# Neighbour-sum loads and result stores of the dense layers move from SyncE's DMA queue to ScalarE's

## The chip, the cores and the metric

The kernel is one program on one core of a Trainium2 chip. The metric is the device time of one execution in microseconds (us). The engines have names of their own in the profile: PE is TensorE's matmul, PEld its weight load, DVE is VectorE, ACT is ScalarE, POOL is GpSimd, SP is SyncE. SP computes nothing here: it waits on semaphores and starts DMA transfers. Each engine works its own program strictly in order, so a wait holds up everything that stands behind it on that engine.

## The reference

Two graph networks over 12500 nodes and 400000 edges, each with a residual and a layer norm behind it:

```
seg_sum, seg_max, cnt = segment sums/max/counts of edge_attr (400000 x 32) by src
h  = concat(seg_sum, seg_max, seg_mean, u)                    # 12500 x 97
x1 = layernorm(x + relu(h @ W1 + b1) @ W2 + b2)               # first network
# second network: two graph convolutions, edges src -> dst, self loops added
dis = 1/sqrt(deg);  conv(h, W, b) = dis * (sum over edges of dis*h[src] + dis*h) + b
out = layernorm(x1 + conv(relu(conv(x1, V1, c1)), V2, c2))
```

Only the two convolutions matter here. The kernel calls them layers q = 0 and q = 1. Both move 64 features per node over the edges; the dense product with V1 and V2 is done per node in the first layer.

## The kernel before

**Ahead of the layers.** The edges are ranked, scattered and scanned (to about 5070 us of the trace), and in that stage ACT also writes a table `counts`, which says for each block of 128 edge groups how many edges come from each of the 98 x 128 nodes. The first network's node work follows (to about 5262 us).

**A layer.** `neighbour_sums(q)` runs over 123 blocks. For a block b, SP's `counts_in` (L506) issues one small transfer, `dst_row`, and two large ones, the two halves z = 0, 1 of the block's counts, each 128 rows of 12544 bytes. The SBUF areas `half[h][z]` are double: the halves of block b+2 use the areas of block b, and SP waits (L513) until PE has finished with them (semaphore `r_half`). Ahead of `dst_row` it waits (L509) until DVE has built the two masks of block b-2 (semaphore `r_built`). PE's `block_sums` (L1018) multiplies 98 pairs of 128x128 by 128x192 per block, and then does two small products for the block before it, `run_sums` (L1009, L1010). DVE's `step(b)` builds the masks (L1493), adds the three parts (L1498) when PE is through with the block, and copies the sums of the block before (L1505). POOL scatters those to the DRAM table `summed[q]` (L615, semaphore `r_put`).

**Node work among the blocks.** From block LAG = 32 on, each seven blocks are a window s = 0 to 12, and after its block j = 0 to 6 something is done for the 7 x 128 nodes of that window (`blocks_with_nodes`, L395). The node work needs the neighbour sums of all blocks below the window, B = LAG + 7s. They come back from DRAM into SBUF `corr` in one load of 7 x 128 rows of 256 bytes. At j = 2, behind `step(B+2)`, DVE's `features` (L1402 to L1421) waits for this load (`m_corr`); in layer 0 PE turns the features at j = 3, multiplies at j = 4 and 5, and DVE forms the result at j = 6; in layer 1 DVE does the whole work, with a square root from ACT (L772), and writes `res`, which goes to `out`. A fourteenth window, LATE, stands behind the last block.

**The order of SP.** The load and the store stand in SP's own row of waits: at j = 2 it waits for the scatters (L524) and `m_cat` (L491) and issues the load (L492), at j = 4 of the next window it waits for the result (L497) and issues the store (L503). Counts of later blocks stand behind them.

Of the kernel before, what the change touches and what calls it, by code (L numbers as in the profile page):

```python
# [27 lines left out]
P = 128  # L28
N, E = 12500, 400000
COLS = E // P  # L30
W = -(-N // P)
NPAD = W * P
LASTROWS = N - (W - 1) * P
# [15 lines left out]
SW = 7  # L49
STEPS = W // SW  # L50
# [3 lines left out]
BLOCKS = -(-(COLS + N - 1) // P)  # L54
# [8 lines left out]
LAG = BLOCKS - (STEPS - 1) * SW  # L63
LATE = STEPS - 1
# [17 lines left out]
def rounds(eng, count, n, body):  # L82


    for k in range(n):
        body(k, k, 0)
    with eng.Fori(1, count // n) as i:
        for k in range(n):
            body(i * n + k, k, i)
    for k in range(count % n):  # L90
        body(count // n * n + k, k, count // n)


def paired(eng, count, body):
    rounds(eng, count, 2, body)


def build(nc, x, src, dst, attr, u, w1, b1, w2, b2, v1, c1, v2, c2, out):
    with ExitStack() as ctx:
# [3 lines left out]
        def pair(name, shape, dt=F32):  # L103
            return [sb(f"{name}{h}", shape, dt) for h in range(2)]

        def sem(name):
            return ctx.enter_context(nc.semaphore(name))

        def dram(name, shape):
            return nc.dram_tensor(name, shape, F32, kind="Internal").ap()  # L110
# [8 lines left out]
        summed = [dram(f"summed{k}", (NPAD, D)) for k in range(2)]  # L119

        def node_view(t):
            return t.rearrange("(w l) f -> l w f", l=P)
# [67 lines left out]
        def areas(at, n, step, *shape, dt=F32):  # L190
# [99 lines left out]
        corr = pair("corr", [P, SW, D])  # L290
# [77 lines left out]
        m_corr = [sem(f"m_corr{h}") for h in range(2)]  # L368
        m_link, m_cat, m_turned, m_copied, m_hid, m_relu, m_node, m_chain, m_var, m_root, m_done = (
            sem(n) for n in ("m_link", "m_cat", "m_turned", "m_copied", "m_hid", "m_relu", "m_node",  # L370
                             "m_chain", "m_var", "m_root", "m_done"))
        m_store = [sem(f"m_store{h}") for h in range(2)]
        r_in = [[sem(f"r_in{h}{z}") for z in range(2)] for h in range(2)]
        r_row = [sem(f"r_row{h}") for h in range(2)]
        r_half, r_built, r_added, r_run, r_kept, r_seen = (sem(n) for n in (
            "r_half", "r_built", "r_added", "r_run", "r_kept", "r_seen"))
        r_put = [sem(f"r_put{h}") for h in range(2)]
# [5 lines left out]
        B_HALF = [BLOCKS - BLOCKS // 2, BLOCKS // 2]  # L383
# [11 lines left out]
        def blocks_with_nodes(eng, step, piece):  # L395


            def seven(s, e, i):
                for j in range(SW):
                    step(s * SW + (LAG + j), (e + j) % 2)  # L400
                    piece(j, s, e, i)

            paired(eng, LAG, lambda b, h, i: step(b, h))
            paired(eng, LATE, seven)

        def at_end(g, count):
            return isinstance(g, int) and g == count - 1

        def at_start(g):
            return isinstance(g, int) and g < 2  # L410

        @block.sync
        def _(sp):
# [72 lines left out]
            def node_load(mode):  # L486
                table = (correction, summed[0], summed[1])[mode]

                def load(g, h, i):
                    if mode or not at_start(g):  # L490
                        sp.wait_ge(m_cat, mode * STEPS + g - 1)  # L491
                    sp.dma_start(corr[h][:, :, :],  # L492
                                 node_view(table)[:, bass.ds(g * SW, SW), :]).then_inc(m_corr[h], 16)
                return load

            def result_store(g, h, i):
                sp.wait_ge(m_done, 2 * STEPS + g + 1)  # L497
                if at_end(g, STEPS):
                    sp.dma_start(out[g * SW * P:(W - 1) * P, :].rearrange("(w l) f -> l w f", l=P),
                                 res[h][:, 0:SW - 1, :]).then_inc(m_store[h], 16)  # L500
                    sp.dma_start(out[(W - 1) * P:N, :], res[h][0:LASTROWS, SW - 1, :]).then_inc(m_store[h], 16)
                else:
                    sp.dma_start(out[0:(W - 1) * P, :].rearrange("(w l) f -> l w f", l=P)[  # L503
                        :, bass.ds(g * SW, SW), :], res[h][:, :, :]).then_inc(m_store[h], 16)

            def counts_in(q, b, h):  # L506
                early = 2 * (b == 0) if at_start(b) else 0
                if q or not at_start(b):
                    sp.wait_ge(r_built, b + (q * BLOCKS - 1 + early // 2))  # L509
                sp.dma_start(dst_row[h], dst_rows[bass.ds(b, 1), :].to_broadcast([P, P])).then_inc(r_row[h], 16)  # L510
                for z in range(2):
                    if q or not at_start(b):
                        sp.wait_ge(r_half, b * 2 + (2 * q * BLOCKS - 3 + early + z))  # L513
                    sp.dma_start(half[h][z].rearrange("p k i -> p (k i)"),
                                 counts[z][bass.ds(b * P, P), :]).then_inc(r_in[h][z], 16)

            def layer(q):
                load = node_load(q + 1)

                def nodes_in(j, s, e, i):  # L520
                    if j == 2:
                        for h in range(2):
                            n = (LAG + SW * e + 1 - h) // 2
                            sp.wait_ge(r_put[h], (s - e) * (8 * SW) + 16 * (q * B_HALF[h] + n))  # L524
                            sp.sem_inc(r_seen, 1)
                        load(s, e, i)
                    if j == 4 and q and not (isinstance(s, int) and s == 0):
                        result_store(s - 1, 1 - e, i)

                blocks_with_nodes(sp, lambda b, h: None if at_start(b) else counts_in(q, b, h), nodes_in)  # L530
                if not q:
                    for b in range(2):
                        counts_in(1, b, b)
                for h in range(2):
                    sp.wait_ge(r_put[h], 16 * (q + 1) * B_HALF[h])
                load(LATE, 1, LATE // 2)
                if q:
                    result_store(LATE - 1, 0, LATE // 2)
                    result_store(LATE, 1, LATE // 2)

            sp.wait_ge(k_scat, 16)
            paired(sp, STEPS, node_load(0))
# [4 lines left out]
            for q in range(2):  # L547
                layer(q)
# [73 lines left out]
        def _(act):  # L622
# [133 lines left out]
            def node_step(mode):  # L756
                F = D if mode else 3 * A
                bias = bcol[:, 3:4] if mode else bias0[:, 0:1]

                def features(g):  # L760
                    act.wait_ge(m_turned, g + (mode * STEPS + 1))
                    nc.scalar.copy(cat_t[0:F], ps_cat[0:F, :]).then_inc(m_copied, 1)  # L762

                def hidden(g):
                    act.wait_ge(m_hid, g + (mode * STEPS + 1))
                    for e in range(2):
                        op = nc.scalar.activation(hid[:, e * HALF:(e + 1) * HALF], ps_hid[e], ACT.Relu, bias=bias)
                    op.then_inc(m_relu, 1)

                def deviation(g):  # L770
                    act.wait_ge(m_var, g + (mode // 2 * STEPS + 1))
                    nc.scalar.activation(stat[:, 2, :], stat[:, 1, :], ACT.Sqrt).then_inc(m_root, 1)  # L772

                def body(g, h, i):
                    if mode == 0:
                        features(g + 1)
                        deviation(g)
                        hidden(g + 1)
                    elif mode == 1:
                        features(g)  # L780
                        hidden(g)
                    else:
                        deviation(g)

                if mode == 0:
                    features(0)
                    hidden(0)
                    paired(act, STEPS - 1, body)
                    deviation(STEPS - 1)
                else:  # L790
                    paired(act, STEPS, body)

            for mode in range(3):
                node_step(mode)
# [760 lines left out]
```

## Time and profile before

| | |
|---|---|
| median of 3 runs | 7601.82 us (7588.05 to 7611.21) |
| profiled execution | 7605.96 us |
| its span, first to last instruction | 7604.2 us |
| mean granted TensorE clock | 0.824 of full |
| PE, DVE, ACT, POOL busy | 69%, 64%, 41%, 47% of the span |
| DMA queue q1 (issued by SP) | 1038.86 MB, 40.3% of the 16 DMA engines |
| DMA queue q10 (issued by ACT) | 497.40 MB, 16.5% |
| the two layers, with what follows | 5262 to 7604 us |

The stages have different limits, so the whole-span shares say little. What is changed lies in the last 2340 us, and its rows are read per stage. In the layers q10 carries nothing before the change: all of its bytes are of earlier stages. A row of the timeline gives the start, the duration, the engine, the line, the operation, and in square brackets the idle time in front of it and what ended it.

### The profile page before, as it was taken

What the parts mean: (1) busy time and instruction counts of PE and PEld (TensorE: products, weight loads), DVE (VectorE), ACT (ScalarE), POOL (GpSimd) and SP (SyncE); (2) the same over time, 40 slices, a digit from 0 to 9 for tenths busy, and PEclk for the clock granted to TensorE, in tenths of its full rate; (3) what the DMA queues carried; (4) which work ended last, traced back from release to release, by engine and by line L of the source; (5) the groups of instructions that cost most, each with busy time, mean ns of one, the idle gap of its engine ahead of it and who ended that gap; (6) DMA issues with size and microseconds to landing.
All of it is one profiled execution on the core that took longest, in us unless ns stands there. A gap on an engine that the chain in (4) does not pass through costs nothing.

```text
span 7604.2 us, 193391 instructions
## 1 busy us (share of the span) xinstructions
PE 5240.1 (69%) x61826; PEld 4479.9 (59%) x61826; DVE 4850.4 (64%) x8324; ACT 3115.0 (41%) x10686; POOL 3567.8 (47%) x3602
## 2 busy tenths in 40 slices
PE   5666666666666666666666620018999988999998
PEld 4555545545555554545555410006999988999998
DVE  8998888888888888888888459986111111112222
ACT  5777767776767776777767410001000000000000
POOL 3567777777777777777777740013110100111101
PEclk7678888888888888888888555556999999999999
DMA  2135555555555555555555336654998888999998
GB/s 83 45 95 156 166 158 156 155 155 158 164 157 155 155 155 165 161 155 155 155 154 171 88 98 273 277 219 165 388 364 331 343 315 312 366 377 362 361 354 325
DMA packets 1169794, 1625.39 MB, mean 214 GB/s; under 512 B 966540, under 2 KB 1064659, under 8 KB 1070230
## 3 DMA queue, kind: packets, MB, share of 16 engines
q1 hardware_dynamic: 1014230, 1038.86, 40.3%
q10 hardware_dynamic: 37872, 497.40, 16.5%
q0 software_dynamic: 116944, 78.84, 4.1%
q8 instruction: 507, 8.31, 0.5%
q14 instruction: 241, 1.97, 0.1%
HBM read 1048.36 MB, written 567.95 MB: 213 GB/s over the span
## 4 chain that ended last, share of the span: by engine, by line
PE 32%; DMA 20%; DVE 15%; issue 14%; POOL 8%; ACT 7%; ACTq 2%; SPq 1%; DVEq 0%; POOLq 0%
PE ps L1018 21%; DVE arena L1339 7%; POOL by_src L584 6%; DMA arena<-in_edge_attr 6%; DMA arena<-counts 5%; DMA arena<-comb 4%; ACT arena L696 3%; DVE arena L1120 3%; PE ps L905 3%; DMA by_src<-arena,rank 3%; DVE arena L1130 3%; ACT arena L675 2%; PE ps L894 2%; DMA summed<-arena,dst_to 1%; PE ps L872 1%
## 5 line engine op out<-in xcount | busy, mean ns | idle before, releaser
L584 POOL DMA_INDIRECT by_src<-arena,rank x3125 | 3010.7, 963 | 1013.8 <-issue 851.3
L1120 DVE TENSOR_TENSOR arena<-ps,arena 128x1568 bf16<-128x1568 bf16 (+3 forms) x2490 | 2467.6, 1040 | 208.0 <-PE ps L905 207.0
L1018 PE MATMUL ps<-arena 128*128 128x192 bf16 x24108 | 2062.3, 248 | 110.7 <-issue 51.5
L1018 PEld LDWEIGHTS ps<-arena 128*128 128x128 bf16 x24108 | 2019.2, 99 | 133.2 <-issue 72.6
L696 ACT CAST arena<-ps 128x392 bf16<-128x392 f32 x3936 | 1845.3, 498 | 12.3 <-issue 2.3
L905 PE MATMUL ps<-arena 128*128 128x98 bf16 x15744 | 1466.3, 230 | 87.2 <-ACT arena L696 46.2
L894 PE MATMUL ps<-arena 128*128 128x98 bf16 x3125 | 733.8, 235 | 1102.8 <-ACT arena L675 1072.6
L615 POOL DMA_INDIRECT summed<-arena,dst_to x246 | 243.3, 989 | 2125.6 <-DVE arena L1505 2093.9
L1498 DVE TENSOR_REDUCE arena<-ps 128x64 f32<-128x192 f32 x246 | 88.0, 358 | 1801.2 <-PE ps L1018 1801.2
L894 PEld LDWEIGHTS ps<-arena 128*128 128x128 bf16 x3125 | 318.8, 102 | 1457.4 <-ACT arena L675 1406.7
L905 PEld LDWEIGHTS ps<-arena 128*128 128x128 bf16 x15744 | 1032.6, 110 | 206.6 <-ACT arena L696 137.5
L675 ACT ACTIVATE arena<-ps 128x98 f16<-128x98 f32 x3125 | 839.5, 269 | 587.9 <-PE ps L881 350.3
L762 ACT COPY arena<-ps 96x896 f32<-96x896 f32 (+1 forms) x28 | 25.2, 901 | 1733.2 <-PE ps L968 1733.2
L896 PE MATMUL ps<-arena 128*128 128x98 f16 x3125 | 721.5, 231 | 0.0
L891 PE MATMUL ps<-high,arena 128*128 128x98 f16 x3125 | 716.2, 230 | 0.0
L682 ACT ACTIVATE arena<-ps 128x512 bf16<-128x512 f32 x782 | 465.9, 596 | 461.7 <-PE ps L875 451.6
L1339 DVE TENSOR_TENSOR_SCAN arena<-arena 128x191 f32<-128x191 f32 (+2 forms) x1088 | 533.9, 573 | 0.6
L1228 DVE TENSOR_REDUCE best<-ps 128x4 f32<-128x392 f32 x782 | 436.6, 558 | 111.6 <-PE ps L928 111.0
L1216 DVE TENSOR_SCALAR arena<-arena,inc_f 128x512 bf16<-128x512 bf16 x782 | 285.0, 364 | 338.9 <-DMA arena<-comb 338.9
L772 ACT ACTIVATE stat<-stat 128x7 f32<-128x7 f32 x28 | 5.9, 211 | 1160.2 <-DVE stat L1462 1160.2
L955 PE MATMUL ps<-ident,whole_w 128*64 128x128 f32 x1 | 0.4, 422 | 591.8 <-DVE whole_w L1357 591.8
L872 PE MATMUL ps<-after_neg,ident_b 128*128 128x512 bf16 x782 | 365.8, 468 | 12.8 <-DVE arena L1216 12.3
(229 smaller groups left out, 5722.7 us busy)
## 6 DMA issues: line engine op xcount, KB each, us to landing
arena<-counts SPq DMA_DIRECT2D x492, 1568.0 KB, 10.6
counts<-arena ACTq DMA_DIRECT2D x246, 1568.0 KB
arena<-comb SPq DMA_DIRECT2D x781, 128.0 KB
running<-arena ACTq DMA_DIRECT2D x15, 6112.0 KB, 24.2
by_src<-arena,rank POOLq DMA_INDIRECT x3125
arena<-in_edge_attr SPq DMA_DIRECT2D x781, 64.0 KB
arena<-by_src SPq DMA_DIRECT2D x15, 3151.5 KB, 24.7
arena<-dst_rows SPq DMA_DIRECT2D x246, 64.0 KB, 9.7
```

Of the source, the lines that this page charges most:

```text
L584: nc.gpsimd.indirect_dma_start(out=by_src, out_offset=bass.IndirectOffsetOnAxis(ap=rank[r][:, k:k + 1], axis=0), in_=rows[r][:, k, :], in_ ...
L675: nc.scalar.activation(snap[k % 2], ps_local, ACT.Copy, scale=1.0 / LOW).then_inc(b_snap, 1)
L682: nc.scalar.activation(same[h][:, 0:n, :].rearrange("p t e -> p (t e)"), ps_same[:, 0:n * P], ACT.Relu, scale=1.0 / LOW).then_inc(b_masked, 1)
L696: nc.scalar.copy(hist_s[e][:, :, j * EH:(j + 1) * EH], ps_hist[(k * JS + j) % 3].rearrange("p (e w) -> p w e", w=W)).then_inc(j_evac, 1)
L872: nc.tensor.matmul(ps_same[:, 0:n * P], ident_b[:, :], after_neg[:, 0:n, :].rearrange("p t e -> p (t e)"), start=True, stop=False, skip_gr ...
L891: nc.tensor.matmul(ps_rank[h][:, t * W:(t + 1) * W], lot[h][:, t, :], high[c][:, :], start=(t == 0), stop=False, skip_group_check=True)
L894: nc.tensor.matmul(ps_local, lo[c][:, j, :, z], hi[c][:, j, :, z], start=False, stop=False, skip_group_check=True).then_inc(b_state, 1)
L896: nc.tensor.matmul(ps_rank[h][:, t * W:(t + 1) * W], lot[h][:, t, :], snap[k % 2], start=False, stop=False, skip_group_check=True).then_in ...
L905: mm = nc.tensor.matmul(ps_hist[(v * JS + j) % 3][:, m * W:(m + 1) * W], hot_lo[u][:, a % EV // 2, :, a % 2], hot_hi[u][:, a % EV // 2, :, ...
L1018: mm = nc.tensor.matmul(ps_out[h], half[h][z][:, k, :], ys[q][:, z * HZ + k, :], start=(z == 0 and k == 0), stop=(z == 1 and k == HZ - 1))
L1120: op = V.tensor_tensor(o[:, z * size:(z + 1) * size], columns[:, :, :].unsqueeze(1).to_broadcast([P, size, m, 2]), key(k).rearrange("p (k ...
L1339: op = V.tensor_tensor_scan(scan_out[h][:, 0:n, at], ctl[:, 0:n], e[:, 1:n + 1, f], before_it, op0, op1)
```

## The change

SP keeps `counts_in` alone. The load (with its waits for the scatters and for `m_cat`) and the store (with its wait for the result) are issued by ACT: in layer 0 the load ahead of ACT's copy of the turned features, in layer 1 the load ahead of the square root and the store right behind it. ACT's loop over 14 windows becomes 13 and one written out.

```diff
             def layer(q):
-                load = node_load(q + 1)
-                def nodes_in(j, s, e, i):
-                    if j == 2:
-                        for h in range(2):
-                            n = (LAG + SW * e + 1 - h) // 2
-                            sp.wait_ge(r_put[h], (s - e) * (8 * SW) + 16 * (q * B_HALF[h] + n))
-                            sp.sem_inc(r_seen, 1)
-                        load(s, e, i)
-                    if j == 4 and q and not (isinstance(s, int) and s == 0):
-                        result_store(s - 1, 1 - e, i)
-                blocks_with_nodes(sp, lambda b, h: None if at_start(b) else counts_in(q, b, h), nodes_in)
+                paired(sp, BLOCKS, lambda b, h, i: None if at_start(b) else counts_in(q, b, h))
                 if not q:
                     for b in range(2):
                         counts_in(1, b, b)
-                for h in range(2):
-                    sp.wait_ge(r_put[h], 16 * (q + 1) * B_HALF[h])
-                load(LATE, 1, LATE // 2)
-                if q:
-                    result_store(LATE - 1, 0, LATE // 2)
-                    result_store(LATE, 1, LATE // 2)
...
+                def load(g, h):
+                    q = mode - 1
+                    for z in range(2):
+                        n = (LAG + SW * h + 1 - z) // 2
+                        act.wait_ge(r_put[z], (g - h) * (8 * SW) + 16 * (q * B_HALF[z] + n))
+                        act.sem_inc(r_seen, 1)
+                    act.wait_ge(m_cat, mode * STEPS + g - 1)
+                    act.dma_start(corr[h][:, :, :], node_view(summed[q])[:, bass.ds(g * SW, SW), :]).then_inc(m_corr[h], 16)
+                def result_store(g, h, i):
+                    act.wait_ge(m_done, 2 * STEPS + g + 1)
...
                     elif mode == 1:
+                        load(g, h)
                         features(g)
                         hidden(g)
                     else:
+                        load(g, h)
                         deviation(g)
+                        result_store(g, h, i)
...
-                    paired(act, STEPS, body)
+                    paired(act, STEPS - 1, body)
+                    body(STEPS - 1, 1, STEPS // 2 - 1)
```

On SP before, in the loop over the windows of layer 0, the load stands between the counts of blocks B+2 and B+3 (L510 is `dst_row`, L514 a half of counts, L524 the wait for the scatters, L492 the load):

```order
L513 ISA
L514 ISA
L514 DMA arena<-counts 128x6272
L513 REGISTER_ALU
L514 DMA arena<-counts 128x6272
L524 ISA
L491 REGISTER_ALU
L492 ISA
L492 DMA corr<-summed 128x7x64
L510 ISA
L510 DMA arena<-dst_rows 128x128
```

On SP after the change the loop of layer 0 holds two blocks and nothing else (here L500 is `dst_row`, L504 a half of counts):

```order
L504 DMA arena<-counts 128x6272
L499 REGISTER_ALU
L500 ISA
L500 DMA arena<-dst_rows 128x128
L503 ISA
L504 ISA
L504 DMA arena<-counts 128x6272
L503 REGISTER_ALU
L504 DMA arena<-counts 128x6272
L87 REGISTER_ALU
L87 COMPARE_AND_BRANCH
```

The load is gone from between the blocks. On ACT before, the loop of layer 1 held only the square roots:

```order
L87 UNCONDITIONAL_BRANCH
L87 ISA
L772 ACTIVATE stat<-stat 128x7
L771 REGISTER_ALU
L772 ACTIVATE stat<-stat 128x7
L87 REGISTER_ALU
L87 COMPARE_AND_BRANCH
```

On ACT after the change each square root (now L763) stands between the load (L749) and the store (L758) of its window:

```order
L746 REGISTER_ALU x2
L748 REGISTER_ALU
L749 ISA
L749 DMA corr<-summed 128x7x64
L762 REGISTER_ALU
L763 ACTIVATE stat<-stat 128x7
L752 REGISTER_ALU
L758 DMA result<-arena 128x7x64
```

The store, which stood at j = 4 of the next window on SP, is now issued as soon as the result is there.

## Rows read from the trace of the kernel before

**Rows 1.** Page, part 2: busy tenths of PE and the DMA engines in 40 slices.

```profile
PE   5666666666666666666666620018999988999998
DMA  2135555555555555555555336654998888999998
```

**Rows 2.** View by stretches: busy us of engines (count), PE clock, DMA share, GB/s.

```profile
5280.00:5535.00 255.00, 255.00 (x3061) 255.00 (x3059) 34.54 (x120) 0.00 (x0) 29.23 (x30) 1.00 1.00 390
5535.00:6431.00 896.00, 845.91 (x9616) 826.09 (x9613) 169.01 (x476) 26.77 (x39) 91.69 (x91) 0.97 0.88 338
...
6740.00:7582.00 842.00, 794.23 (x9281) 786.61 (x9280) 186.37 (x524) 2.53 (x12) 89.30 (x91) 0.98 0.92 361
```

**Rows 3.** Timeline of PE, node work of one window of layer 0.

```profile
6401.45 0.93 PE L968 MATMUL ps<-ident,arena 128*96 128x128 f32 x7
...
6410.81 1.77 PE L974 MATMUL ps<-arena,v_s 64*128 64x448 f32 x4
...
6421.03 1.73 PE L986 MATMUL ps<-v_s,arena 128*128 128x64 f32 x14
```

**Rows 4.** Timeline of SP around one load of layer 0.

```profile
5609.07 0.33 SPq L514 DMA_DIRECT2D arena<-counts  x1
5616.89 0.38 SPq L492 DMA_DIRECT2D corr<-summed  x1
5617.31 0.56 SPq L510 DMA_DIRECT2D arena<-dst_rows  x1
5617.92 0.90 SPq L514 DMA_DIRECT2D arena<-counts  x2
...
5629.14 0.33 SPq L510 DMA_DIRECT2D arena<-dst_rows  x1
5631.18 4.37 SPq L514 DMA_DIRECT2D arena<-counts  x2
```

**Rows 5.** Timeline of DVE, features of the same window and the masks behind.

```profile
5626.65 0.62 DVE L1416 TENSOR_TENSOR arena<-arena,dis 128x448 f32<-128x448 f32 x1
...
5628.76 0.35 DVE L1493 SCALAR_TENSOR_TENSOR arena<-arena,dst_of,upto 128x128 f32<-128x128 f32 x1
```

**Rows 6.** Timeline of PE, first matmuls of five blocks with the idle before them.

```profile
5626.95 8.25 PE L1018 MATMUL ps<-arena 128*128 128x192 bf16 x98 [0.48 <-DMA arena<-counts]
...
5799.56 1.14 PE L1018 MATMUL ps<-arena 128*128 128x192 bf16 x6 [3.80 <-issue]
5804.96 9.55 PE L1018 MATMUL ps<-arena 128*128 128x192 bf16 x92 [4.27 <-issue]
...
5834.72 9.90 PE L1018 MATMUL ps<-arena 128*128 128x192 bf16 x98 [2.77 <-DMA arena<-counts]
...
6995.05 10.61 PE L1018 MATMUL ps<-arena 128*128 128x192 bf16 x98 [4.79 <-issue]
```

**Rows 7.** Waits of SP over the layers: for what, total us, times, longest.

```profile
SPq L525 <- DMA summed<-arena,dst_to: 200.3, 26, 8.7
```

**Rows 8.** Line L514 in 6500 to 6750: issue to landing of counts.

```profile
DMA to landing us min/median/max: 9.2/10.4/11.1
```

**Rows 9.** Line L492, all: issue to landing of the loads.

```profile
DMA to landing us min/median/max: 2.7/2.9/6.2
```

**Rows 10.** Line L514, all: issue to landing of counts.

```profile
DMA to landing us min/median/max: 6.2/10.6/19.5
```

**Rows 11.** DMA queues in 2549 to 2551: packets, MB, share of 16 engines.

```profile
q10 hardware_dynamic: 60, 0.75, 95.2%
...
q1 hardware_dynamic: 60, 0.01, 2.4%
```

**Rows 12.** DMA queues in 2541 to 2543.5, q10 at rest.

```profile
q1 hardware_dynamic: 1025, 0.19, 37.8%
```

**Rows 13.** Timeline, two issues ahead of the stretch of rows 11.

```profile
2543.79 0.83 ACTq L702 DMA_DIRECT2D counts<-arena  x2
...
2544.53 0.37 SPq L454 DMA_DIRECT2D arena<-in_edge_attr  x1
```

More of the change, by code:

```diff
@@ L494, in node_load @@
                 return load
[L496 to L504, printed above, removed]
             def counts_in(q, b, h):
@@ L768, in hidden @@
                     op.then_inc(m_relu, 1)
+                def load(g, h):
[8 more added lines that the diff above has]
+                    act.wait_ge(m_done, 2 * STEPS + g + 1)
+                    if at_end(g, STEPS):
+                        act.dma_start(out[g * SW * P:(W - 1) * P, :].rearrange("(w l) f -> l w f", l=P),
+                                     res[h][:, 0:SW - 1, :]).then_inc(m_store[h], 16)
+                        act.dma_start(out[(W - 1) * P:N, :], res[h][0:LASTROWS, SW - 1, :]).then_inc(m_store[h], 16)
+                    else:
+                        act.dma_start(out[0:(W - 1) * P, :].rearrange("(w l) f -> l w f", l=P)[
+                            :, bass.ds(g * SW, SW), :], res[h][:, :, :]).then_inc(m_store[h], 16)
                 def deviation(g):
```

## The prediction

> **What bounds the kernel now.** I read the page's slices first: the last fifteen, the two layers, are the only ones in which PE and the DMA engines are both near nine tenths [rows 1]. Then the view by stretches, cut where node work begins. In the plain part of layer 0 PE is busy for all 255 us and the DMA share is 1.00 at 390 GB/s; in the parts with windows the share falls to 0.88 and 0.92 and PE is no longer always busy [rows 2]. The reader is to see that the plain part has no slack on either side and that what can be won lies in the windows. A plain block is 98 + 4 matmuls; 3061 of them are 30 blocks in 255 us, 8.50 us each [rows 2]. The 91 blocks of the windows would take 774 us; layer 0 adds PE's own node matmuls, 0.93 + 1.77 + 1.73 = 4.4 us per window, of which 0.1 each overlaps its neighbour: 4.1 [rows 3], 13 x 4.1 = 54.
>
> Layer 0 spends 896 us there, so 896 - 774 - 54 = 68 are lost. Layer 1 spends 842, so 68 are lost too [rows 2]. Part of this is no DMA matter: at the head of a turn of PE's loop (14 blocks) it waits for instructions, 3.80 + 4.27 us idle and 1.14 + 9.55 for matmuls that take 8.25 elsewhere, 10.5 us together; in layer 1 4.79 + 10.61 - 8.25 = 7.2 [rows 6]. There are four of these in each layer: 42 and 29 us. What is left is 26 us in layer 0, **2.0 per window**, and 39 us in layer 1, **3.0 per window**. These 65 us are all that the change can win; they are the waits of PE for counts behind each load.
>
> Their cause stands in SP's timeline. The last half was issued at 5609.07, then SP waited for the scatter, the load went at 5616.89 and the next halves at 5617.92 [rows 4]; L525 cost SP 200.3 us in 26 waits, 7.7 each [rows 7]. PE's areas came free at about 5613.3 (half a block behind 5609.07), so the first half is issued 4.6 us late and the DMA queue runs dry. For the same reason the load then meets an empty queue and lands in 2.9 us [rows 9].
>
> **What the change removes.** The 4.6 us of lateness, and the idle DMA time around the load (0.08 to 0.12 of the share in rows 2, some 2 us of a layer 1 window of 62.5). If nothing else came of it, PE would wait no longer in layer 0 (-26 us). In layer 1 the DMA engines stay a bound: 7 blocks take 7 x 8.50 = 59.5 us at 390 GB/s, and the load and the store (0.23 MB each) 1.2 us more at that rate, 60.7, against 62.5 now: -1.8 x 13 = -23. Together -49, and since small jitter stays, -45.
>
> **What it adds.** The load now runs on q10 beside a q1 that is never dry. How two such queues share the engines is in the trace of an earlier stage. There ACT had issued two transfers of 12544-byte rows at 2543.79 and SP one of 128-byte pieces at 2544.53 [rows 13]. From 2549 to 2551 the queues moved 60 packets each: 60 large ones, 0.75 MB, and 60 small ones, 0.01 MB [rows 11]. With q10 at rest q1 moved 1025 in 2.5 us [rows 12]. So the engines take **one packet of each in turn**, and a transfer of small pieces advances at 30 packets a us beside large ones. The load is 7 x 128 = 896 pieces. At 30 a us it needs 30 us as long as counts are pending, against 2.9 now. The counts hardly notice.
>
> The Trainium skill, "DMA: Bandwidth & Descriptors", section "Queues, rings and completion order", says that an engine drains a whole packet of typically 9 to 17 descriptors from one queue before it switches. By that, if counts took turns of one row and the load turns of a dozen pieces, the load would be through in a few us (the first rival below); rows 11 have one against one and speak against it, but for 128-byte pieces only.
>
> Who waits: DVE. With t the time of the load's issue (5616.89), it wants the load at t + 9.8 (5626.65), needs 2.0 us for three operations (four in layer 1, 2.7), then builds the masks, which end at t + 12.2 [rows 5]. Behind the masks stands SP: `dst_row` at 5629.14 came right after them, and the half it precedes was due at 5631.18, t + 14.3 [rows 4, 5]. This is block B+5. So SP is not freed of the load; it is coupled to it by DVE.
>
> **Layer 1, step by step.** Up to t + 9.5 SP issues all halves to block B+4 without hindrance. They land 10.4 us after issue [rows 8], so at t + 19.5, and q1 is then dry. By then about 19.5 x 30 = 585 pieces of the load are in, and the rest, with what is left of the store on the same queue, takes 1 us more at the 410 a us of rows 12. Load landed: t + 20.5. DVE 2.7 + 0.7, so SP issues at t + 23.9, and the half lands 6.2 us later (the least of rows 10), t + 30.1. PE is through with block B+4 at t + 0.5 + 3 x 8.5 = t + 26. It waits **4.1 us**, in place of the 3.0 lost now. When the counts are later than 10.4 (PE has then already waited in the window before, and the landing may come just in time, 12.7 after issue), the same sum gives 6. I take the middle, 5.1, for the nine windows without a loop head: +2.1 x 9 = +19. In the four windows with one, PE's 7 us of idle let the counts catch up, and the wait is about 1: -2 x 4 = -8. Longer waits also bring slow stretches: the block behind a wait of 2.77 took 9.90 instead of 8.25, that behind 0.48 took 8.25 [rows 6], and the granted clock is 0.97 and 0.98 in the windows against 1.00 in the plain part [rows 2]. 1.65 x 9 = 15, of which I take half, since the counts catch up meanwhile: +8. Layer 1: **+19 us**.
>
> **Layer 0.** PE's 4.1 us of node work per window let the counts catch up, so they land sooner than 10.4, near 8, and the load at t + 17 to t + 18. PE wants the turned features behind block B+3, at t + 0.5 + 2 x 8.5 + 0.4 = t + 17.9, and DVE has them 2.0 after the load: PE waits 1 to 2 us there, and has none of the 2.0 that it loses now on counts. -1 to 0 per window: **-4 us**.
>
> **At no cost.** ACT is busy 27 us of 896 and 3 of 842 [rows 2], so a wait on it holds nobody but its own chain; the issues (0.4 us) hide there. The store goes earlier and nobody waits for it. Between the layers and at the end the load waits for the last scatter, as before, and the queue is nearly empty then: 0 (bounds -3 and +3).
>
> **Sum.** -4 + 19 = +15 us on the profiled execution's 7605.96, so 7621. The median shown is 4 us lower, 7601.8, which gives 7617; I say 7618. Bounds of this case: -10 (all latencies as in layer 0) to +55 (6 us and a full slow stretch in each window of layer 1).
>
> **Rivals.** *The load gets through in time.* If the pieces of 256 bytes travel in larger turns, the load lands before t + 9.8 in every window, and SP's 4.6 us are won: -45, 7557 (7545 to 7580). For it: queue q1 is only just saturated, so any small gap would pass a great many pieces. Against it: rows 11. *The wait feeds on itself* (the slower side). The store's pieces, issued about 10 us ahead of the next load on the same queue, stand before it; from t + 22 on, DVE is so late that PE's `run_sums` behind block B+4 (t + 26) waits for it as well, and every window of both layers carries a slow stretch. From a landing at t + 22 this decides: layer 1 loses 8.5 instead of 3 per window in nine windows, +50, layer 0 +2 x 13 = 26: 7602 + 76 = 7678. For it: landings of counts reach 19.5 us [rows 10]. Against: a queue that runs dry ends each wait. *The change shifts the same wait.* DMA is the bound, what is won at SP is lost at DVE, to the us: -10 to +5, 7600.
>
> **Chances.** Forecast 0.45, load in time 0.26, feeding on itself 0.19, shift alone 0.10. A measurement of this kernel tells 0.3% (23 us) from nothing. Of the forecast's own case two fifths lie over +23, nearly all else is within. Slower: 0.45 x 0.40 + 0.19 = 0.37. Faster: 0.26 x 0.95 + 0.45 x 0.04 + 0.01 = 0.28. Same: 0.35. The range takes the forecast's case (7592 to 7657) and reaches to the price of either rival: 7558 to 7672. The likeliest case's own range is 7592 to 7657.
>
> **What would show it.** Loads: issue to landing rises from 2.9 to 15 to 22 us. DVE: a wait for `corr<-summed` ahead of L1416 and L1418 in nearly each window, 5 to 12 us. SP: no wait for `summed`, but one for the masks once a window. PE: in layer 0 a wait for DVE ahead of the turned features, in layer 1 one of 3 to 6 us for counts at block B+5 (j = 5) instead of two or three of 1 us at j = 3 and 4. DMA share in layer 1's windows near 0.90, not above 0.93. If the loads land in under 10 us, step "one packet in turn" is wrong and the time is about 7557. If they land late and the time still falls, the coupling by DVE is wrong.

## The result and the profile after

The changed kernel takes 7737.65 us (median of 4 runs, 7736.38 to 7746.77) against 7599.89 for the kernel before: ratio **1.018**, 95% interval 1.0168 to 1.0192. The forecast was 7618 us and a range to 7672. The direction of the likeliest case is right, the size is not: 138 us instead of 15, and outside the range.

The profiled execution has a span of 7734.6 us. Its page, part 2, in the slices of [rows 1], with the rate below:

```profile
PE   5666666666666666666666500059998988998887
DMA  2135555555555555555555256628987887998887
GB/s 82 45 100 164 154 156 165 155 157 163 155 154 160 163 154 160 162 155 154 167 154 153 49 201 273 288 93 345 363 326 305 316 312 281 389 359 325 327 334 283
```

In the slices with windows PE and DMA stand about one tenth lower than before. The view by stretches, columns as in [rows 2], first layer 0's windows, then layer 1's:

```profile
5524.00:6486.00 962.00, 872.58 (x9610) 848.93 (x9608) 166.65 (x475) 26.73 (x39) 88.23 (x91) 0.94 0.82 314
6794.00:7713.00 919.00, 812.64 (x9286) 804.43 (x9285) 184.76 (x525) 2.53 (x12) 88.25 (x91) 0.94 0.84 331
```

Against [rows 2] layer 0 went from 896 to 962 us and layer 1 from 842 to 919: +66 and +77. This is the whole loss and a little more, since the layers of this execution began 11 us earlier than those of the one before (span 7734.6 against 7604.2). Of the 143 us, 98 are idle time of PE (50 to 89 us and 48 to 106) and 45 are longer busy time (846 to 873 and 794 to 813), with a granted clock of 0.94 in both where it was 0.97 and 0.98. The DMA engines are idle more (0.88 and 0.92 to 0.82 and 0.84). The plain parts are as before.

Where the time stands, from the waits over both layers (who waits for what: total us, times, longest). Before the change:

```profile
PE ps L1018 <- DMA arena<-counts: 45.8, 42, 2.8
DVE arena L1416 <- DMA corr<-summed: 14.5, 1, 14.5
DVE arena L1418 <- DMA corr<-summed: 5.8, 1, 5.8
```

After it:

```profile
DVE arena L1411 <- DMA corr<-summed: 154.8, 14, 13.6
DVE arena L1413 <- DMA corr<-summed: 152.4, 14, 13.0
PE ps L1013 <- DMA arena<-counts: 85.6, 24, 7.7
PE ps L963 <- DVE arena L1416: 78.8, 14, 18.7
```

DVE's features (now L1411 in layer 0 and L1413 in layer 1) wait 11 us on average for each load. Before, they waited for one load in each layer only, the last. The load's issue to landing, against [rows 9]:

```profile
DMA to landing us min/median/max: 2.6/20.1/22.1
```

One window of layer 0, timeline in order of time: ACT's load, SP's counts (L500 `dst_row`, L504 the halves), DVE and PE:

```profile
5612.04 0.39 ACTq L749 DMA_DIRECT2D corr<-summed  x1
...
5617.28 4.13 SPq L504 DMA_DIRECT2D arena<-counts  x2
...
5632.80 0.62 DVE L1411 TENSOR_TENSOR arena<-arena,dis 128x448 f32<-128x448 f32 x1 [11.06 <-DMA corr<-summed]
...
5634.80 1.73 PE L963 MATMUL ps<-ident,arena 128*96 128x128 f32 x7 [4.82 <-DVE arena L1416]
...
5635.45 0.34 SPq L500 DMA_DIRECT2D arena<-dst_rows  x1
...
5636.32 10.23 PE L1013 MATMUL ps<-arena 128*128 128x192 bf16 x98
```

The load is issued at t = 5612.04 and lands 20.7 us later. SP goes on issuing counts without the old wait, up to t + 9, and then issues nothing for 14 us, since the masks it waits for stand behind DVE's wait. PE gets the features that it has to turn at t + 22.8, has waited 4.82 us, and then runs slowly: 7 transposes in 1.73 us (0.93 in [rows 3]) and 98 matmuls in 10.23 (8.25 in [rows 6]). In layer 1, with the load at 6945.90:

```profile
6968.28 0.63 DVE L1413 TENSOR_TENSOR arena<-arena 128x448 f32 x1 [13.00 <-DMA corr<-summed]
...
6972.41 0.85 SPq L504 DMA_DIRECT2D arena<-counts  x2
...
6980.53 10.53 PE L1013 MATMUL ps<-arena 128*128 128x192 bf16 x98 [7.73 <-DMA arena<-counts]
```

Here PE does not need the features but the counts that SP sent late: issued at t + 26.5, they land 8.1 us later, and PE has waited 7.73 us.

While the load crawls, the DMA queues moved this between 5617 and 5620 (packets, MB, share of 16 engines):

```profile
q1 hardware_dynamic: 99, 1.17, 93.1%
q10 hardware_dynamic: 97, 0.02, 3.7%
```

97 pieces of 256 bytes went beside 99 packets of q1, 93 of them rows of 12544 bytes. Equal counts alone would also come of turns of a dozen packets on both sides. The order of the single packets speaks against that: 69 of the 97 pieces are followed 14 or 15 ns later by the start of a row of 12544 bytes. In turns of a dozen pieces most would have another piece behind them, so piece and row alternate one by one.

The load did not crawl all the way, though. Its first piece went 3.4 us after the issue, and from 5615 to 5617 the queues moved:

```profile
q1 hardware_dynamic: 75, 0.60, 77.7%
q10 hardware_dynamic: 375, 0.10, 21.1%
```

Here the counts' queue had gaps, and 375 of the load's 896 pieces passed in 2 us.

### The profile page after: what moved, and what is told of

Its sections match the earlier page's. It is cut to its first block, busy times and chain, and to the rows that moved or that the text cites. A ratio compares the mean times of both kernels' runs of the same rounds, so it can differ in the third digit from the quotient of the medians.

```text
span 7734.6 us, 193880 instructions
## 1 busy us (share of the span) xinstructions
PE 5302.2 (69%) x61826; PEld 4538.4 (59%) x61826; DVE 4849.3 (63%) x8324; ACT 3114.1 (40%) x10686; POOL 3557.8 (46%) x3602
## 4 chain that ended last, share of the span: by engine, by line
PE 28%; DMA 25%; DVE 16%; issue 13%; ACT 7%; POOL 7%; ACTq 2%; SPq 1%; DVEq 1%; POOLq 0%
PE ps L1013 17%; DVE arena L1334 7%; DMA arena<-in_edge_attr 7%; DMA corr<-summed 6%; POOL by_src L556 6%; DMA arena<-comb 4%; ACT arena L668 3%; DVE arena L1115 3%; DMA by_src<-arena,rank 3%; PE ps L900 3%; DVE arena L1125 3%; ACT arena L647 2%; DMA summed<-arena,dst_to 2%; DMA arena<-counts 2%; PE ps L889 1%
## 5 line engine op out<-in xcount | busy, mean ns | idle before, releaser
L1013 PE MATMUL ps<-arena 128*128 128x192 bf16 x24108 | 2098.3, 250 | 148.5 <-DMA arena<-counts 85.6
L1013 PEld LDWEIGHTS ps<-arena 128*128 128x128 bf16 x24108 | 2054.5, 100 | 172.6 <-issue 79.7
L889 PEld LDWEIGHTS ps<-arena 128*128 128x128 bf16 x3125 | 320.7, 103 | 1437.6 <-ACT arena L647 1385.0
L900 PEld LDWEIGHTS ps<-arena 128*128 128x128 bf16 x15744 | 1037.0, 110 | 206.3 <-ACT arena L668 139.2
L763 ACT ACTIVATE stat<-stat 128x7 f32<-128x7 f32 x28 | 5.9, 211 | 1236.4 <-DVE stat L1457 1236.4
L870 PEld LDWEIGHTS ps<-arena 128*128 128x128 bf16 x3125 | 295.4, 116 | 142.6 <-issue 87.0
```

The costliest lines, as they stand in the source:

```text
L889: nc.tensor.matmul(ps_local, lo[c][:, j, :, z], hi[c][:, j, :, z], start=False, stop=False, skip_group_check=True).then_inc(b_state, 1)
L900: mm = nc.tensor.matmul(ps_hist[(v * JS + j) % 3][:, m * W:(m + 1) * W], hot_lo[u][:, a % EV // 2, :, a % 2], hot_hi[u][:, a % EV // 2, :, ...
L1013: mm = nc.tensor.matmul(ps_out[h], half[h][z][:, k, :], ys[q][:, z * HZ + k, :], start=(z == 0 and k == 0), stop=(z == 1 and k == HZ - 1))
```

## The experiments

The theory T has two parts: the two queues' packets are taken in turn, so the load's 896 pieces crawl while counts are pending; and DVE, late by that, holds SP's next counts through the masks. The rivals: the stores hurt (S), the DMA engines are full, whatever the pieces (B), a load issued by ScalarE is slow in itself (A), the landing is pieces times the time of a turn (L); Q, C and P are explained in the expectations that name them. Edits are shown shortened. All ratios are to the kernel before on the same chip, with their 95% intervals; "windows" is the sum of the 13 windows of layer 0 and of layer 1 in the profiled execution, from PE's block ends, where the kernel before has 895 and 842 and the change 962 and 919.

**Which half of the change.** Only the stores on ScalarE:

```diff
-                    if j == 4 and q and not (isinstance(s, int) and s == 0):
-                        result_store(s - 1, 1 - e, i)      # SyncE
...
                         deviation(g)
+                        result_store(g, h, i)              # ScalarE
```

> Only the stores of results move to ScalarE; the loads stay on SyncE as before. Theory T (packets of the two queues are taken in turn; the load's 896 small pieces crawl beside the counts, VectorE waits for it, and SyncE's next counts wait for VectorE): nobody waits for a store, so the time is that of before, 7590 to 7610 us; the stores take 13 to 24 us to land. Rival S (it is the stores that hurt, by their small writes beside the counts): layer 1 loses some 6 us per window, 7665 to 7690.

Measured: ratio 0.9994 (0.9984 to 1.0003), windows 893 and 838. No change. The stores landed 6.4 us after issue (median), not 13 to 24; why they were so quick was not settled. Rival S falls.

Only the loads on ScalarE, the stores back on SyncE as before:

> Only the loads move to ScalarE; the stores stay on SyncE. Theory T: nearly the whole loss of the change is here, 7715 to 7745 us; VectorE waits 10 to 13 us for each load. Rival S: layer 1 is as before, 7665 us or less. Rival Q (in layer 1 the store's pieces, issued 11 us ahead on the same queue, keep the load waiting): layer 1 loses 2 to 4 us less per window than with the change, 7690 to 7710.

Measured: ratio 1.0189 (1.017 to 1.0207), windows 954 and 921, loads 20.0 us. The whole loss is in the loads. Rival Q (a store's pieces ahead in the same queue) falls too: without such stores layer 1 loses as much.

**The pieces.** The table `summed` is laid out so that the seven rows that a partition needs stand together, by another target row for each scatter (the node's window, its place in the block, its block in the window).

```diff
-act.dma_start(corr[h][:, :, :], node_view(summed[q])[:, bass.ds(g * SW, SW), :])
+act.dma_start(corr[h][:, :, :].rearrange("p w f -> p (w f)"), summed[q].rearrange(
+    "(g l w) f -> g l (w f)", l=P, w=SW)[bass.ds(g, 1), :, :].rearrange("a l f -> (a l) f"))
...
+V.tensor_scalar(dst_int, dst_part[1], 147, None, ALU.mult)             # block // 7
+V.tensor_scalar(dst_int, dst_int, 10, None, ALU.logical_shift_right)
-V.scalar_tensor_tensor(mark[1], mark[1], FAR, dst_of[:, 1:BLOCKS + 1], ALU.mult, ALU.add)
+V.scalar_tensor_tensor(mark[1], mark[1], FAR, dst_part[1], ALU.mult, ALU.add)
+V.scalar_tensor_tensor(mark[1], dst_part[0], float(SW), mark[1], ALU.mult, ALU.add)
+V.scalar_tensor_tensor(mark[1], dst_int, float(SW * P - SW), mark[1], ALU.mult, ALU.add)
```

> The change, with the table of neighbour sums laid out so that a window's load is 128 pieces of 1792 bytes instead of 896 of 256; the stores stay in small pieces on ScalarE. Theory T: 8 pieces per DMA engine need 8 turns, so in layer 0 a load lands 4 to 7 us after issue, VectorE no longer waits there, and layer 0's windows take 64 us instead of 71.6; in layer 1 the store's pieces stand ahead of the load in the same queue, so it still lands after 15 to 20 us. Sum: 7737 - 13 x 7.5 = 7640 us, 7625 to 7660. Rival B (the load is slow because the DMA engines are full, whatever its pieces): landing near 20 us in both layers, 7730 to 7745.

Measured: ratio **0.9927** (0.991 to 0.9944), 7550.57 us against 7603.65, windows 872 and 817. The same bytes in 128 pieces turn a loss of 1.8% into a gain of 0.7%, so rival B falls. Two numbers of T's expectation missed. The landing in layer 0 is 8.7 to 11.1 us, not 4 to 7, since the first pieces go only some 3.5 us after the issue; and in layer 1, where the store stands ahead in the same queue, it is 9 to 14.5 and not 15 to 20, so this layer gained as well. The waits of this kernel over both layers:

```profile
DVE arena L1419 <- DMA corr<-summed: 37.1, 13, 5.6
DVE arena L1417 <- DMA corr<-summed: 24.4, 10, 13.7
...
PE ps L1014 <- DMA arena<-counts: 10.0, 12, 2.0
```

PE waits 10.0 us for counts in all, against 45.8 before and 85.6 with the change: this is where the gain lies that the change could have had.

The same with the stores on SyncE:

> Loads of 1792-byte pieces on ScalarE, stores on SyncE. Theory T: the loads land after 4 to 7 us in both layers, and what was to be won at SyncE's wait is won: layer 0's windows near 64, layer 1's near 61 us, 7550 to 7580 us, faster than before. Rival B: 7720 to 7745. Rival C (the wait of SyncE costs nothing before, PE waits for another reason): loads land fast but the time is that of before, 7590 to 7610.

Measured: ratio 0.9934 (0.9917 to 0.995), windows 871 and 815. As T says and not C (the old wait costs nothing): with the load in time, SyncE's old wait was worth removing. Where the stores stand shows no difference (the intervals overlap widely).

The long pieces in the kernel before, the load still on SyncE:

> The kernel before, with the load as 128 pieces of 1792 bytes, still on SyncE behind its wait for the scatters. Theory T (before the change the loss is the hole in the counts that SyncE's wait makes, not the load's own pieces): 7590 to 7605 us, within 0.2% of before, windows near 65 and 62 us. Rival B (the small pieces are the cost in both kernels): about 7550 us, as with the long pieces on ScalarE.

Measured: ratio 0.9993 (0.9983 to 1.0003), windows 888 and 845. Long pieces alone, with the same new target rows of the scatters, bring nothing; the move alone costs 1.8%, and both together gain 0.7%.

**The coupling by VectorE.** The change, with one line more:

```diff
-                    if j == 2:
+                    if j == (4 if q else 2):
                         features(s, e, i)
```

> The change, with VectorE's features of layer 1 at j = 4 instead of j = 2; loads and stores as in the change. Theory T (the loss comes from VectorE, which waits 10 to 13 us for a load that takes 20, and holds SyncE's counts by its masks): in layer 1 VectorE now wants the load 27 us after issue, so it no longer waits, though the load still lands after about 20 us; layer 1's windows fall from 70.7 to about 61 us, layer 0 stays at 71.6: 7737 - 13 x 9.5 = 7614 us, 7600 to 7635. Rival B (full DMA engines slow the counts themselves while a load crawls beside them): layer 1 stays near 70 us per window, 7720 to 7740.

Measured: ratio 1.0028 (1.0015 to 1.0041), 7641.66 us, some 6 over the expected 7635, on a chip where the kernel before took 7614; windows 953 and **808**. Line L749 (the load) in layer 1 of this kernel, then the view of layer 1's windows by stretches:

```profile
DMA to landing us min/median/max: 18.1/23.9/26.5
```

```profile
6811.00:7618.00 807.00, 784.51 (x9278) 781.88 (x9278) 186.19 (x524) 2.52 (x12) 89.06 (x91) 0.98 0.96 377
```

Loads are later than ever, 23.9 us, and layer 1 is 111 us faster than with the change and 34 faster than before. So in layer 1 the late load costs nothing by itself; what costs is that DVE waits for it ahead of the masks. A load crawling beside the counts does not make PE wait for them: 3.1 us in all in this layer, at a DMA share of 0.96. For layer 0 this was not tried: there PE itself waits for the features. Nor was the later place tried in the kernel before, so how much of the 34 us is its own gain is open.

**SyncE held again.** The change, with SP waiting at j = 2, once for the landing of ACT's load, once for the scatters only:

```diff
+                def nodes_in(j, s, e, i):
+                    if j == 2:
+                        sp.wait_ge(m_corr[e], i * 16 + 16 * ((q + 1) * STEPS // 2 + 1))   # landing
...
+                            sp.wait_ge(r_put[h], (s - e) * (8 * SW) + 16 * (q * B_HALF[h] + n))   # scatters
```

> The change, with SyncE at j = 2 waiting until ScalarE's load has landed before it issues further counts. Theory T (a load is slow only because counts are pending beside it): the queue of counts is dry, the load lands in about 3 us, VectorE does not wait; SyncE goes on some 3 us later than before, which costs up to 3 us in each of 26 windows: 7620 to 7690 us, faster than the change though SyncE is held. Rival A (a load issued by ScalarE is slow in itself, 20 us): SyncE is held until then and the time is far over the change, 7850 or more.

Measured: ratio 1.0105 (1.0086 to 1.0124), 7691.58 us, windows 933 and 877. Line L754, the load:

```profile
DMA to landing us min/median/max: 2.6/3.1/6.3
```

From the same engine and queue, with no further counts issued beside it, the load takes 3.1 us: rival A falls. Holding SyncE for the landing is better than not holding it at all, and worse than before.

> The change, with SyncE at j = 2 waiting for the scatters as before (without issuing the load) and then issuing counts at once. Theory T: at its issue the load finds the queue of counts dry, but the next counts start within 1 us and are taken in turn with it from then on, so it lands after 12 to 18 us, VectorE waits 3 to 8 us, and SyncE's old wait is there too: 7640 to 7730 us. Rival P (what counts is only that the queue is dry when the load is issued): 3 us to landing, time of before, 7590 to 7610.

Measured: ratio 1.0073 (1.0047 to 1.0099), windows 923 and 863. The loads (L756):

```profile
DMA to landing us min/median/max: 2.8/7.6/20.8
```

The time is in the expected range; the landing is not. Most loads took 7 to 8 us and eight of 28 took 12 to 21. Both T (12 to 18 each) and P (the queue need only be dry at the issue, 3 each) missed. The single packets show more: at least 650 of a load's 896 pieces went in its first 5 us, also in the late ones. In the eight late loads 17 to 89 pieces were left after 8 us and went slowly, in the one that landed after 19.4 us some two or three a us. Why pieces were left in some windows and not in others is open.

**Is a crawling load as long as its pieces?** Each load as two of 896 pieces of 128 bytes:

```diff
+for f in range(0, D, A):
+    act.dma_start(corr[h][:, :, f:f + A], node_view(summed[q])[:, bass.ds(g * SW, SW), f:f + A])
```

> The change with each load as two transfers of 896 pieces of 128 bytes, twice as many pieces for the same bytes. Theory T: a load crawls beside the counts until SyncE, held by VectorE, lets their queue run dry, and then the rest goes fast; so twice the pieces cost little: landing 21 to 26 us, 7737 to 7800 us. Rival L (the landing is simply pieces times the time of a turn, whatever VectorE does): landing near 40 us, 26 windows some 19 us longer each, about 8200 us.

Measured: ratio 1.0164 (1.0145 to 1.0183), windows 945 and 919, the second transfer of a pair landing after 17 to 23 us in 25 of the 26 windows. Rival L falls: twice the pieces cost nothing. In the pair issued at 5696.44 and 5697.06 some 870 pieces passed within 2 us in a gap between counts and some 430 within 2 us when the counts ran out; only in between did they go in turn with the rows.

**The version that beats both.** Long pieces on ScalarE together with the later features of layer 1, and beside it the kernel with long pieces again:

> Loads of 1792-byte pieces on ScalarE together with the features of layer 1 at j = 4. Theory T: the loads that still land late in layer 1 (up to 14.5 us) no longer hold VectorE, and PE's last 10 us of waits for counts go: 3 to 10 us under the same kernel with features at j = 2, ratio to before 0.991 to 0.993. Rival: layer 1 is at the limit of the DMA engines already, no difference to 0.1%.

> The kernel with 1792-byte pieces on ScalarE and the features at j = 2 once more, beside the other on the same chip: ratio to before 0.9927 as measured, within 0.991 and 0.9945.

Measured: **0.9912** (0.9898 to 0.9926), 7553.14 us against 7617.15 on that chip, windows 871 and 809; and 0.9928 (0.9913 to 0.9943) for the other, windows 868 and 816. PE's waits for counts fall to 3.5 us in the first. The medians lie 9.6 us apart as expected, but the intervals overlap. Layer 1's windows took 809 us in the first, against 815 to 817 in the three kernels with long pieces and the features at j = 2: that the later features add to it is likely and not shown.

## Why the prediction was wrong

**Right, by its steps.** What bounds the windows, and what could be won: the four kernels in which loads of long pieces come from ScalarE take 868 to 872 us in layer 0, where 774 + 54 + 42 = 870 was computed with nothing lost, and 0.7 to 0.9% in all, 47 to 64 us, where 65 was the limit. One packet in turn: 97 against 99, and in the order of the packets. The Trainium skill ("DMA: Bandwidth & Descriptors", "Queues, rings and completion order") states that an engine drains a whole packet of typically 9 to 17 descriptors from one queue before it switches. Had the load taken turns of a dozen pieces against one row, it would have been through in a few us, an estimate from that figure; here the pieces of 256 bytes went one by one, and the measurement decides. DVE's waits (11 us, forecast 5 to 12), the coupling of SP by the masks, the places where PE waits (the features in layer 0, block B+5 in layer 1) came as written. Stores cost nothing. The first block of layer 1 ends 46.0 us behind the last of layer 0 before, 44.7 after.

**Right by luck.** The loads of layer 1 land after 17.4 to 22.1 us, and 20.5 was forecast, but not by its sum. The sum had 30 pieces a us from the issue on, 585 by the time the counts ran out. In fact, of the load issued at 7093.33, no piece went for 3.6 us, then some 30 a us, then 599 within 2 us in a gap between counts, and the last 225 at 10 to 57 a us until it had landed at t + 17.7. The errors cancel. The rival "gets through in time" had reckoned with such gaps ("any small gap would pass a great many pieces"); they came, and did not suffice.

**Too high a floor.** "The DMA engines stay a bound", 60.7 us for a window of layer 1 without a loop head. With late features and short pieces such windows took 59.5 to 61.0 us, five of the nine exactly 59.5, so the load and the store need no time of their own, and layer 1 came to 808 where the forecast's best was 819.

**Wrong: the sizes, in four terms.** The step that failed is the price of the late load: 7 us more of waiting and 8 of slow clock were booked, and PE's idle time grew by 98 and its busy time by 45.

1. *Layer 0, "near 8, and the load at t + 17 to t + 18".* I let PE's node work drain the counts' backlog. Loads landed at t + 20 (median), the halves around the one shown 11.4 us after issue. As I read it, SP's old hole had worked off the backlog once a window, and without it nothing does before the load; this was not tried by itself. PE then waits 4.6 us on average at the features (60.1 in 13 windows), not 1 to 2.
2. *"of which I take half" for the slow clock in layer 1, and none in layer 0.* In all 26 windows of the changed kernel the granted clock fell to half, from 2.4 to 1.2 GHz, during or just behind PE's wait. In layer 0 at j = 4 the block period is 17.0 us where it was 9.3: 4.8 of wait and 2.9 of slow PE. In layer 1 the block behind the wait shown takes 10.53 instead of 8.25. From 5262 us to the end the half-clock stretches sum to 278 us after, 144 before. The kernel before had slow stretches too, so the net cost is the 45 us by which PE's busy time grew; 8 were booked.
3. *Layer 1, "the least of rows 10" [rows 10] and t + 23.9.* SP issued at t + 26.5 and the half took 8.1 us, not 6.2, so PE waited 7.7 where I took 5.1. In the nine windows without a loop head the wait was 3.9 to 7.7 us, 6.8 on average. Here the least of a distribution was no estimate for the first transfer behind a pause.
4. *"in the four windows with one ... about 1".* The waits of PE for its instructions did not save the windows in which they fall: PE waits there 4.1 to 5.1 us for counts as well. Those windows take 73.2 to 74.5 us, which is 7.2 for the loop's head and still 7 over the 59.5.

Together: layer 0 lost 5 us per window where nothing was forecast, layer 1 lost 5.9 where 1.5 was. The rival "feeds on itself" named a landing from t + 22 and slow stretches in every window; it had the second right, but its price (76 us) was too low as well, and its mechanism, the store ahead of the load and `run_sums` waiting, is not what happened (the second experiment has no stores on ACT and loses as much, and ahead of `run_sums` PE waited for DVE 0.8 us in all). The forecast's own sign, a DMA share near 0.90 in layer 1's windows, did not come either: it was 0.84.

The upper bound failed by its making: it was the sum with layer 1's terms alone at their worst (+55), while layer 0 depends on late landings as much and went to its worst too. And the range, said to reach to the price of either rival, ended at 7672 where the slower rival stood at 7678; the measured 7737.65 is beyond both.

## What to carry to other kernels

When an in-order engine's wait is taken out of a stream of transfers, look at what the hole did for others: here it gave the small load a dry queue and 2.9 us, and the load's consumer was what paced the stream. Count the pieces of a transfer before it is put on a queue of its own beside one of long rows. Beside the counts 896 pieces took 20 us and 128 pieces with the same bytes 9.7, so a layout with fewer, longer pieces (or a consumer placed later) must come first; but pieces times a turn is no forecast, since gaps in the other queue pass hundreds of them (1792 pieces took no longer than 896). And price a wait of PE by what stands behind it too: behind the two waits shown, of 4.8 and 7.7 us, the half clock cost 2 to 3 us more.

## What the runs showed that was not expected

A load of 128 pieces, 8 per DMA engine, still needs 9.7 us beside the counts, of which 3.5 pass before its first piece. A load that is issued 1 us ahead of the counts lands after 7 to 8 us in most windows and 12 to 21 in others, for the sake of its last few dozen pieces. And the holes of SyncE's wait, which look like pure loss, cost only some 50 us (what their removal gave with long pieces), while taking them away under loads of short pieces cost 138.
